# Twelve-stage decoder on one core: the step order of the two scans and of the latents' cross attention

**Trace summary.** The page is one execution under the profiler, slowest core; times in us unless marked ns, Lnnn a source line. Parts: engine busy times, 40 slices in busy tenths (PEclk is TensorE's granted clock), DMA queues, the critical chain, the costliest instruction groups (busy, mean ns, idle before and its releaser), DMA issues. The chain is left out here.

```text
span 4290.1 us, 53020 instructions
## 1 busy us (share of the span) xinstructions
PE 3237.2 (75%) x17693; PEld 2077.1 (48%) x17693; DVE 2423.4 (56%) x6479; ACT 1654.5 (39%) x3713; POOL 1408.1 (33%) x1086
## 2 busy tenths in 40 slices
PE   5888888767952667776688888757869857767898
PEld 3666666545631232332465666534656622325655
DVE  6787875355334888888232332344552258884543
ACT  3656565111212455454233333323712234445521
POOL 3666665102443454445121121220002035540110
PEclk7888888888986888889899999968969978899999
DMA  3000000301442000000000000011021110000000
GB/s 92 5 9 6 9 6 8 131 17 45 127 121 81 0 1 0 0 0 0 15 8 1 1 1 1 8 31 81 2 99 40 43 42 1 0 8 21 2 1 20
DMA packets 71034, 116.12 MB, mean 27 GB/s; under 512 B 28689, under 2 KB 58537, under 8 KB 68018
## 3 DMA queue, kind: packets, MB, share of 16 engines
q1 hardware_dynamic: 61170, 86.50, 6.0%
q0 software_dynamic: 9600, 26.23, 2.4%
HBM read 88.58 MB, written 24.12 MB: 26 GB/s over the span
## 5 line engine op out<-in xcount | busy, mean ns | idle before, releaser
L1244 POOL TENSOR_TENSOR L_attn_state<-L_attn_state,L_attn_ccol 128x1024 f32<-128x1024 f32 x192 | 453.1, 2360 | 528.4 <-DVE L_attn_state L1237 527.1
L1237 DVE TENSOR_TENSOR_SCAN L_attn_state<-L_attn_decay,bank 128x1024 f32<-128x1024 f32 x192 | 438.4, 2283 | 41.2 <-ACT L_attn_decay L1214 16.0
L1203 PE MATMUL bank<-L_attn_state,ident 128*128 128x512 f32 x768 | 420.9, 678 | 22.7 <-POOL L_attn_state L1244 22.7
L1197 PE MATMUL bank<-L_attn_parts,L_attn_select 96*128 96x512 bf16 x384 | 138.6, 443 | 255.7 <-DVE bank L1229 240.9
L1123 POOL TENSOR_TENSOR L_xattn_prob<-L_xattn_prob,L_xattn_inv 128x1024 f32<-128x1024 f32 x64 | 121.2, 1895 | 567.2 <-DVE L_xattn_inv L1106 567.2
L1214 ACT ACTIVATE L_attn_decay<-L_attn_dt,L_attn_A 128x512 f32<-128x512 f32 x384 | 256.1, 716 | 130.8 <-DVE L_attn_state L1237 116.5
L1229 DVE TENSOR_TENSOR bank<-L_attn_dtx,bank 128x1024 f32<-128x1024 f32 x192 | 236.0, 1229 | 59.1 <-PE bank L1197 52.9
L1203 PEld LDWEIGHTS bank<-L_attn_state,ident 128*128 128x128 f32 x768 | 164.6, 217 | 187.9 <-issue 129.5
L1197 PEld LDWEIGHTS bank<-L_attn_parts,L_attn_select 96*128 96x128 bf16 x384 | 30.0, 102 | 391.7 <-DVE bank L1229 339.9
L1047 ACT ACTIVATE L_xattn_prob<-L_xattn_masked,L_xattn_low 128x256 f32<-128x256 f32 x256 | 126.9, 497 | 209.2 <-DVE L_xattn_low L1101 127.3
L1219 ACT COPY L_attn_ccol<-bank 128x512 f32<-128x512 f32 x192 | 111.8, 582 | 235.0 <-PE bank L1197 140.5
(11 more groups left out here) (603 smaller groups left out, 7608.7 us busy)
## 6 DMA issues: line engine op xcount, KB each, us to landing
L_ffn_ew<-in_L_ffn_experts SPq DMA_DIRECT2D x4, 3072.0 KB, 21.0
L_ffn_made<-L_ffn_yout SPq DMA_DIRECT2D x24, 512.0 KB, 3.0
L_ffn_w<-in_L_ffn_w SPq DMA_DIRECT2D x4, 2048.0 KB, 13.8
L_xattn_ctx<-in_ctx_rows SPq DMA_DIRECT2D x3, 2048.0 KB, 8.4
L_ffn_rows<-L_ffn_xh SPq DMA_DIRECT2D x8, 512.0 KB, 2.9
L_ffn_made<-L_ffn_yout SPq DMA_DIRECT2D x12, 256.0 KB, 2.1
L_attn_rows<-in_x SPq DMA_DIRECT2D x16, 128.0 KB, 5.6
turned<-L_attn_rows SPq DMA_DIRECT2D x16, 128.0 KB, 2.3
```

The source lines that it names most:

```text
L1197: pe.matmul(self.spread.bank(2 * N + i)[:, :], self.select[:, NSTATE * i + n, :], parts[:, :], start=True, stop=True).then_inc(*self.sprea ...
L1203: t = pe.matmul(self.y[unit % len(self.y)][m][:, :], self.c.ident[:, :], self.state[N % 3][:, m, :], start=n == 0, stop=n == 15)
L1237: dve.tensor_tensor_scan(flat(self.state[N % 3]), flat(self.decay[N % 2]), flat(self.drive), 0.0, ALU.mult, ALU.add).then_inc(*self.scanne ...
L1244: pool.tensor_tensor(state[:, :, :], state[:, :, :], self.ccol[N % 2][:, :].unsqueeze(1).broadcast_to([P, 2, GT]), ALU.mult).then_inc(*sel ...
```

**Timings so far.**

| what | value |
|---|---|
| median of three runs | 4291.81 us |
| the profiled execution, its own time | 4291.41 us |
| span of the profile | 4290.1 us |
| busy: TensorE / VectorE / ScalarE / GpSimd | 3237.2 / 2423.4 / 1654.5 / 1408.1 us |
| scans (VectorE, L1237), first and last start | 192, from 1391.0 to 3839.8 us |
| scores of the latents (TensorE, L961), first and last start | 2092.5 to 2760.1 us |
| matmul of a mask row onto all partitions (L908), two records | 0.48 us |
| weighing of the states (GpSimd, L1244), mean of one | 2360 ns |
| decay (ScalarE, L1214, two for each step), mean of one | 716 ns |

**Computes.**

```python
# block 3: mamba (d_inner 512, 16 states)
xc = silu(conv(x_inner)); ssm = xc @ W_xproj
dt = softplus(dt_raw @ W_dt + b_dt)
A_bar = exp(einsum('bsd,dn->bsdn', dt, A))
B_bar = (dt * xc)[..., None] * Bp[:, :, None, :]
h = Ab * h + Bb                        # the scan along the sequence
y_t = einsum('bdn,bn->bd', h, c)       # the sum over the states
out = residual + ((y + xc * D) * silu(z)) @ W_out
# block 4: latents' cross attention (16 heads of 64)
lat = layernorm(latents); kv_input = concat([layernorm(features), lat], 1)
sim = (lat @ Wq) * SCALE @ (kv_input @ Wk).T      # by head
sim = where(kv_mask, sim - max(sim), -inf)
out = (softmax(sim) @ (kv_input @ Wv)) @ Wo
# block 9: the second scan, with the same A_bar, BX, states and einsum with Cm
```

**Change tried.** Every step that stood for a matmul and its emptying is split: "turn" and "turned", "q" and "qcopy", "spread" into "brow", "drive", "crow", "decay", "ccol", "scan" into "scan" and "weigh", and so on. Each gets a due time in a table, in steps (or units) from its own period's start, and the list is sorted by due time by two functions that other stages use already. B's and C's rows count their fills in PSUM separately, each with the bank that it had. The mask is loaded onto all partitions by the DMA and turned into a penalty row there, in place of a matmul of a row of ones and a copy out of bank 7. A few waits are added where the order no longer implies them. Arithmetic and the number of other instructions stay.

```diff
-        self.latest = {}
+        self.latest, self.begun, self.complete = {}, 0, 0
...
+
+    def made(self, n):
+
+        assert n == self.complete and n < self.begun
+        self.complete += 1
+        return self.full.up()
...
-            ("wo", name + "_wo", [P, 8, D], F32), ("affine", name + "_affine", [P, 4, KC], F32), ("keep", name + "_mask", [1, NSEQ * P], U8)]
+            ("wo", name + "_wo", [P, 8, D], F32), ("affine", name + "_affine", [P, 4, KC], F32), ("keep", every_row(name + "_mask", NSEQ * P), [P, NSEQ * P], U8)]
+
+
+LATENTS_BY_UNIT = {"score": -0.06, "low": (-0.06, 0.72), "exp": (0.58, 1.11), "invert": 1.37, "flip": (2.15, 2.29), "flipped": (2.31, 2.4),
+                   "mix": 2.61}
+LATENTS_BY_SEQUENCE = {"turn": -2.96, "turned": -2.96, "q": (-2.57, -1.04), "qcopy": (-2.42, -1.18), "kcopy": (-2.38, -1.34, -0.67, -0.54),
+                       "k": (-2.11, -1.46, -0.78, -0.67), "hidden": -0.49, "vcopy": (-0.37, 0.17, 0.49, 0.81), "v": (-0.35, 0.07, 0.39, 0.64),
+                       "unmix": (4.77, 6.27), "out": 6.63, "add": 6.89}
+LATENTS_BY_GROUP = {"stats_other": -11.44, "stats_outer": -6.96, "apply_outer": -5.74, "apply_other": -4.85, "stats_inner": -3.89,
+                    "apply_inner": -3.38}
...
+        for step in LATENTS_BY_GROUP:
+            yield step, 0
+        yield "hidden", 0
+        for what, copied, times in (("turn", "turned", 1), ("q", "qcopy", 2), ("k", "kcopy", 4)):
+            for n in range(times):
+                yield what, n
+                yield copied, n
+        first = ("hidden", "turn", "turned", "q", "qcopy", "k", "kcopy")
+        due = chain(due_by(LATENTS_BY_UNIT, 1, range(UNITS)), due_by(LATENTS_BY_SEQUENCE, 4, range(NSEQ)), due_by(LATENTS_BY_GROUP, 16, range(1, NGROUP)))
+        yield from as_due([(time, kind, n) for time, kind, n in due if kind not in first or n >= {"q": 2, "qcopy": 2, "k": 4, "kcopy": 4}.get(kind, 1)])
...
-        elif what == "hide":
-            at = side[what, n]
-            for gone in side.before(at):
-                pe.wait_ge(*gone)
-            pe.matmul(side.bank(at)[:, 0:P], c.ones[0:1, 0:P], hide[:, n, :], start=True, stop=True).then_inc(*side.full.up())
...
+        elif what == "hidden":
+            if n >= 2:
+                dve.wait_ge(*score[1].emptied(4 * (n - 2) + 3))
+            else:
+                dve.wait_ge(*cleared.at(0))
+            dve.tensor_scalar(hidden[n % 2][:, 0:P], w["keep"][:, n * P:(n + 1) * P], 0.0, 1e30, ALU.is_equal, ALU.mult).then_inc(*hid.up())
...
-        self.spread = Fills(s, "spread", banks, "va")
+        self.brow, self.crow = Fills(s, "brow", banks[0:1], "v"), Fills(s, "crow", banks[1:2], "a")
...
-        if what == "spread":
+        if what in ("brow", "crow"):
+            fills, first = (self.brow, 0) if what == "brow" else (self.crow, NSTATE)
             if n == 0:
                 pe.wait_ge(*ready)
-            for i in range(2):
-                for gone in self.spread.before(2 * N + i):
-                    pe.wait_ge(*gone)
-                pe.matmul(self.spread.bank(2 * N + i)[:, :], self.select[:, NSTATE * i + n, :], parts[:, :], start=True, stop=True).then_inc(*self.spread.full.up())
+            for gone in fills.before(N):
+                pe.wait_ge(*gone)
+            pe.matmul(fills.bank(N)[:, :], self.select[:, first + n, :], parts[:, :], start=True, stop=True).then_inc(*fills.full.up())
...
-        if what == "spread":
+        if what == "decay":
...
+        elif what == "ccol":
...
+MAMBA_BY_STEP = {"decay": -1.54, "brow": -0.98, "drive": -0.5, "ccol": -0.36, "crow": -0.31, "scan": 0.15, "sum": 1.59, "weigh": 3.32}
+MAMBA_BY_UNIT = {"finish": 17.89}
+MAMBA_BY_GROUP = {"stats": -34.94, "square": -30.84, "apply": -28.37, "turned": (-27.3, -26.85), "turn": (-27.2, -26.61), "moved": -26.95,
+                  "innered": (-25.91, -25.42, -25.25, -23.25), "inner": (-25.55, -25.15, -24.14, -23.66), "conv": (-24.55, -24.25, -24.13, -21.77),
+                  "gate": (-22.9, -22.63, -21.15, -19.74), "gated": (-21.74, -21.7, -21.53, -19.46), "silu": -17.27, "project": -15.3,
+                  "projected": -15.04, "rows": -13.73, "delta": -12.65, "relu": -11.79, "deltas": -11.51, "split": -10.61, "soften": (-7.09, -3.99),
+                  "step": (-1.84, 2.37), "out": (35.35, 37.03), "add": (36.41, 38.1)}
 
...
+        yield from as_due(chain(due_by(MAMBA_BY_STEP, 1, range(32 * NGROUP)), due_by(MAMBA_BY_UNIT, 16, range(2 * NGROUP)), due_by(MAMBA_BY_GROUP, 32, range(NGROUP))))
...
+SSM_BY_STEP = {"decay": -1.45, "brow": -1.16, "drive": -1.16, "crow": -0.74, "ccol": -0.71, "weigh": -0.54, "scan": -0.51, "sum": 1.53}
+SSM_BY_GROUP = {"stats": -15.8, "square": -15.59, "wholes": -15.26, "whole": -15.02, "root": -14.76, "apply": -14.71, "moved": -14.27,
+                "shift": -14.22, "turn": (-11.57, -10.66), "turned": (-11.06, -10.85), "pad": (-10.26, -9.32), "inner": (-10.2, -10.11),
+                "conv": (-9.68, -8.62), "normal": (-8.74, -8.46), "convs": (-8.73, -8.54), "rooted": (-8.27, -8.22), "back0": -7.53,
+                "project": -6.77, "silu": -6.75, "rows": -6.67, "ranks": -6.45, "rank": -6.43, "split": -5.9, "relu": (-5.64, -3.14),
+                "delta": (-4.68, -4.18), "soften": -2.19, "step": -1.2, "finish": 17.04, "back": (18.02, 18.6), "moments": (18.42, 18.65),
+                "last": 18.71, "lastroot": 19.25, "out": (19.4, 21.18), "add": (20.01, 20.7)}
 
...
+        yield from as_due(chain(due_by(SSM_BY_STEP, 1, range(16 * NGROUP)), due_by(SSM_BY_GROUP, 16, range(NGROUP))))
```

More of the change, by code:

```diff
@@ L73, in before @@
     def before(self, n):
+        self.begun = n + 1
         return [self.emptied(n - len(self.banks))] if n >= len(self.banks) else []
@@ L857, in order @@
     def order():
[L858 to L863, removed]
-        yield "begin", 0
[L865 to L893, removed]
@@ L1021, in scalar @@
             act.wait_ge(*w.ready)
-        elif what == "turn":
-            at = side[what, n]
+        elif what == "turned":
+            at = side["turn", n]
             act.wait_ge(*side.filled(at))
@@ L1029, in scalar @@
             t.then_inc(*side.done(at))
-        elif what == "q":
+        elif what == "qcopy":
             a, half = divmod(n, 2)
-            at = side[what, n]
+            at = side["q", n]
+            if a >= 2 and half == 0:
+                act.wait_ge(*score[1].filled(4 * (a - 2) + 3))
             act.wait_ge(*side.filled(at))
@@ L1083, in vector @@
             inner.apply(n, lambda b: u[:, b, :], lambda b: lat[n % 2][:, b, :])
[L1084 to L1088, removed]
+        elif what == "hidden":
[4 more added lines that the diff above has]
+            dve.tensor_scalar(hidden[n % 2][:, 0:P], w["keep"][:, n * P:(n + 1) * P], 0.0, 1e30, ALU.is_equal, ALU.mult).then_inc(*hid.up())
+        elif what == "kcopy" and n % 2:
             empty_k(dve, dve.tensor_copy, n)
-        elif what == "v" and n % 2 == 0:
+        elif what == "vcopy" and n % 2 == 0:
             empty_v(dve, dve.tensor_copy, n)
[L1092 to L1103, removed]
+        elif what == "low":
+            i, j = divmod(n, 2)
+            if i % 4 == 0 and j == 0:
+                dve.wait_ge(*hid.at(i // 4))
+            if i >= 2:
+                dve.wait_ge(*softened.at(i - 2, j))
+            dve.wait_ge(*score[j].filled(i))
+            for m in range(2):
+                h = 2 * m + j
+                t = dve.tensor_tensor_reduce(masked[i % 2][:, h, :], score[j].bank(i)[:, m * 2 * P:(m + 1) * 2 * P], hidden[i // 4 % 2][:, :], 1.0, 3e38,
+                                             ALU.add, ALU.min, low[:, i % 2, h:h + 1])
+            t.then_inc(*score[j].done(i))
         elif what == "invert":
@@ L1106, in vector @@
             dve.reciprocal(inv[:, n % 3, :], total[:, n % 3, :]).then_inc(*inverted.up())
-        elif what == "flip" and n % 2:
+        elif what == "flipped" and n % 2:
             empty_flip(dve, dve.tensor_copy, n)
-        elif what == "out":
-            at = side[what, n]
+        elif what == "add":
+            at = side["out", n]
             dve.wait_ge(*side.filled(at))
@@ L1215, in scalar @@
             t.then_inc(*self.decayed.up())
+        elif what == "ccol":
             if N >= 2:
                 act.wait_ge(*self.weighted.at(N - 2))
-            act.wait_ge(*self.spread.filled(2 * N + 1))
-            act.copy(self.ccol[N % 2][:, :], self.spread.bank(2 * N + 1)[:, :]).then_inc(*self.spread.done(2 * N + 1))
+            act.wait_ge(*self.crow.filled(N))
+            act.copy(self.ccol[N % 2][:, :], self.crow.bank(N)[:, :]).then_inc(*self.crow.done(N))
     def vector(self, what, N, dtx, ready):
         dve, n = self.c.nc.vector, N % 16
-        if what == "spread":
+        if what == "drive":
             if n == 0:
@@ L1227, in vector @@
                 dve.wait_ge(*self.scanned.at(N - 1))
-            dve.wait_ge(*self.spread.filled(2 * N))
```

(100 more changed lines are left out.)

101 lines of the change are left out of this document (40 added, 61 removed).

**After the run.** Run time went down by 3.6%.

The kernel takes 4135.38 us after the change (median of 4 runs, 4132.57 to 4138.93), against 4291.55 us for the kernel before on the same chip: a ratio of 0.9636, 95% interval 0.9619 to 0.9652. The profiled execution took 4137.42 us, its span 4135.9 us.

| block, in us of the profile | before | after | difference |
|---|---|---|---|
| first scan, from its first memset to its last add | 710.7 | 658.9 | -51.8 |
| latents, from there to its own last add | 730.8 | 628.7 | -102.1 |
| blocks between, to the first memset of the second scan | 671.0 | 670.9 | -0.1 |
| second scan, to its last add | 408.4 | 402.1 | -6.3 |
| before the first and after the last of these | 1769.2 | 1775.3 | +6.1 |

What follows compares the result with a forecast made beforehand. TensorE was taken to bound the latents and VectorE the scans, with only their waiting removable. Gains of 30 (first scan), 27 (second) and 50 us (latents) sum to 107: 4291.8 - 107 = about 4185 us, range 4100 to 4262.

Steps and rivals of the forecast that it cites:

- The latents' term: Latents' block: without 16 mask matmuls and with copies spread by due time, 50 of 100 us of TensorE's gaps go.
- half of some 100 us of gaps must stay: Latents' block: only 50 of 100 us go, since the side bank stays single and its ScalarE and VectorE round trips remain.
- The mask matmuls: Latents' block: 16 mask matmuls of 0.5 us and as many side bank stops go, part of the 50 us.
- The first scan's term: First scan: B's row, due early and apart from C's row and the sums, arrives in time; 30 of 72 us go.
- the long SiLU steps: First scan: two long SiLU steps still hold ScalarE and delay decays, so not all 72 us of waiting go.
- VectorE's other work stays: Scans: scan and drive stay at 450 us of 128 steps, as does VectorE's other work; only waiting can go.
- The second scan's term: Second scan: VectorE idles 13 us in 100, some 48 us in 360; 27 us of it go.
- The rival, due times that don't fit: Scans: misplaced steps block ready ones, 0.3 us more in each of 192 steps, 58 us, 4350 us; chance of slower 0.11.

**Why the prediction was right in its direction and short in its size.**

The forecast was 4185 us (range 4100 to 4262), 107 us less: 50 us in the latents' cross attention, 30 us in the first scan, 27 us in the second. The time was 4135.38 us, 156.2 us less than 4291.55 us and inside the range. By blocks of the profile the gains were 102, 52 and 6 us: two terms were too small and one too large, so a part of the misses cancelled, which is luck.

**The main cause.** In the old list a unit's masking (VectorE) and exponentials (ScalarE) stood right behind its scores. Each engine runs its list in order, so ScalarE waited for VectorE's masking (127.3 us from the first score to the last add) while copies that TensorE needed next stood behind. Splitting the exponentials from the scores let those copies pass: afterwards ScalarE still waited 83.5 us for masking, but TensorE's longest wait for a copy came to 11.7 us in all, against 28.8 before. With everything as changed and masking and exponentials alone put back behind the scores, the kernel took 4231.22 us and the latents' block 731.8 us, against 628.7 us after the change and 730.8 us before: the whole gain of the block, two thirds of the kernel's. With the copies alone put back behind their matmuls it took 4126.91 us and the block 628.1 us: once the exponentials are out of the way, the copies' own places are worth nothing here. Masking and exponentials were moved together in these kernels, and only with TensorE's new order, so what each of the three adds is not shown. The Trainium skill (TensorE: Matmul & The Clock Gate, section "Architectural detail: the array is 16× 32×32, not 1× 128×128") calls the queues of ScalarE and VectorE strict FIFO; the trace agrees: with masking and exponentials put back, ScalarE idled 1.45 us for masking in front of an exponential, and a copy that TensorE waited 3.06 us for ran only behind it, though its input was there before the exponential began.

**The latents' term, 50 us, was mis-sized: 102 us.** The step that failed was the reasoning that half of some 100 us of gaps must stay because one bank remains and its round trips remain. The bank stayed single and every copy stayed, and yet TensorE's gaps fell from 103.9 to 24.8 us between the first and the last score. The rest is the second thing left out: TensorE's busy time fell as well, by 18.5 us. An estimated 7 us of that are the mask matmuls that went (15 of 0.48 us); the rest goes with the clock. Of two kernels with the same instructions, the one with masking and exponentials put back behind the scores had 570.7 us of busy time at a mean granted clock of 0.96, the one with only the copies put back 546.7 us at 1.00, the upper level of 2.4 GHz. The timeline of the kernel before shows one place where the lower level came in (TensorE: start, duration, idle before):

```profile
2222.87 3.78 PE L928 MATMUL bank<-L_xattn_kvT,L_xattn_wq 128*128 128x128 f32 x16 [2.05 <-ACT L_xattn_kvT L1027]
...
2229.78 2.05 PE L928 MATMUL bank<-L_xattn_kvT,L_xattn_wq 128*128 128x128 f32 x16
```

Sixteen matmuls of the same shape take 3.78 us behind a gap of 2.05 us, at a granted clock of 0.50 (1.2 GHz), and 2.05 us without one, at 1.00. Not every gap does this: of the 15 such batches behind a wait in the kernel before, 8 took 2.87 to 3.79 us and 7 took 2.05 us, four of these behind a gap of 2.04 or 2.05 us. After the change the gap was 0.72 us in 14 of 15 cases and 1.59 us in one, and all 15 batches took 2.05 us. The Trainium skill (Perfetto Trace Analysis, section "Matmul Optimizations") asks for matmuls back to back in batches because the engine scales its power with its use. The trace agrees as far as the clock goes, with the two levels above.

**The mask matmuls, forecast as part of that gain, brought nothing in the old order.** There the mask change alone made the kernel slower, 4306.99 us (ratio 1.0038), and the latents' block 14 us longer: the wait for the mask's copy (12.8 us) went, and the one for the turned rows, behind the exponentials, grew from 28.8 to 51.0 us. Behind these longer gaps (2.55 to 3.88 us) 14 of the 15 batches of queries took 3.40 to 3.78 us. What the mask change is worth in the new order was not tried.

**The first scan's term, 30 us, was mis-sized: 52 us.** Its mechanism held, and its size nearly: between the first and the last scan VectorE's idle time fell by 35.1 us (77.6 to 42.5). The drive's wait for B's row fell from 36.5 to 17.6 us, and with C's row put right behind B's it was 30.4 us and the block 682.6 instead of 658.9 us. The forecast that the long SiLU steps would go on delaying decays failed: the scan's wait for decays fell from 11.9 to 2.9 us. And the step that VectorE's other work stays failed: its busy time fell by 14.0 us in that stretch, and over the whole block from 591.5 to 576.9 us with 457 instructions in both. The first tap of the convolution, before and after (count, then ns min, median, max):

```profile
L1437 DVE TENSOR_SCALAR L_attn_xc<-L_attn_xi,L_attn_cols x16: 541/1607/1610, 1350.8 to 1803.3; 128x512 f32<-128x512 f32 x16
```

```profile
L1398 DVE TENSOR_SCALAR L_attn_xc<-L_attn_xi,L_attn_cols x16: 521/540/1449, 1353.6 to 1756.8; 128x512 f32<-128x512 f32 x16
```

Before, the twelve of these during the scans all followed a drive and met GpSimd's weighing of the states; the new list places ten of the twelve where GpSimd is idle. That is 19.3 - 8.2 = 11.1 us of VectorE's time.

**The second scan's term, 27 us, failed: 6 us.** The forecast was that about half of VectorE's idle time would go; none went (46.3 us before, 48.0 us after, between the first and the last scan), and the 6 us are busy time, which fell by 8.2 us. Its drive's wait for B's rows did fall, from 16.4 to 6.1 us. But the new table placed the projection at once behind ScalarE's SiLU, and VectorE, in order, stood three times 4.6 us for it while its scans were ready. This wait was there before as well: over the block it grew from 12.9 to 19.3 us, and the next wait in the same chain, for the rank, from 1.7 to 6.6 us. With that part of the chain 0.9 of a step later the block took 391.4 us instead of 402.1 us.

**The rival, due times that don't fit,** forecast at 4350 us, showed in this small block alone, where longer waits in the chain took up what the drives no longer waited. The block gained little by it; it did not become slower.

**What to carry to other kernels.**

Where engines run one list in order, look not at what the starved engine waits for, but at what stands ahead of that in the other engine's list: an instruction that waits for a third engine blocks every ready copy behind it, even if its engine is mostly idle. Give such an instruction a later place first (here, within the new order, that alone moved the block from 731.8 to 628.7 us), and test a split by tying one kind of step at a time. After a new order, look again for a step that stands at once behind its producer on the bounding engine, and for short instructions of VectorE that have come to lie beside GpSimd's long ones.

**What the hardware showed that was not expected.**

VectorE's tensor_scalar of 128x512 takes three times as long beside a GpSimd tensor_tensor of 128x1024: 1.60 to 1.61 us in all twelve meetings in the kernel before, 0.54 to 0.55 us in the four cases alone. One meeting in the kernel before, GpSimd and VectorE (start, duration):

```profile
1609.08 2.35 POOL L1244 TENSOR_TENSOR L_attn_state<-L_attn_state,L_attn_ccol 128x1024 f32<-128x1024 f32 x1 [1.34 <-DVE L_attn_state L1237]
...
1608.97 1.23 DVE L1229 TENSOR_TENSOR bank<-L_attn_dtx,bank 128x1024 f32<-128x1024 f32 x1
1610.11 1.60 DVE L1437 TENSOR_SCALAR L_attn_xc<-L_attn_xi,L_attn_cols 128x512 f32<-128x512 f32 x1
```

GpSimd's instruction ends at 1611.43, VectorE's at 1611.71, 0.28 us later. The drive, with one input in PSUM, ran beside GpSimd in its usual 1.23 us. The Trainium skill (SBUF — State Buffer, section "Who interferes with whom") describes one pair of SBUF ports that VectorE's two-port modes and GpSimd lock for a whole instruction, the second one blocking. The trace agrees in the times, for the tensor_scalar and for the cast that took 1.60 instead of 0.41 us; in which mode VectorE ran, it does not show.
